# Attention slots on one core: the next head's queries and keys projected ahead of the sum over the values

## The diff under test

In a slot, TensorE does the projections of the next queries and keys straight behind the scores, and the sum over the values behind those. The ring's order, ScalarE's and VectorE's orders follow: ScalarE copies the high half of the queries behind the first exponential, that of the keys behind the third and that of z behind the fourth; VectorE makes the low half of the queries, then takes the last reciprocal, then makes the low halves of the keys and of z. In the slots with h == 14, the transposes of the next normalized input also come ahead of the sum over the values.

```diff
 def slot_uses(g):
     uses = [("s", g, n) for n in range(3)]
-    if g >= BEHIND:
-        uses.append(("z", g - BEHIND))
     if h == H - 2 and b < LAST:
         uses += [("ln", b + 1, k) for k in range(KT)]
     if ahead:
         uses += [("q", g + 1), ("k", g + 1)]
+    if g >= BEHIND:
+        uses.append(("z", g - BEHIND))
...
# ScalarE
                     act.activation(blk, blk, ACT.Exp, bias=neg_max[:, i:i + 1], scale=-1.0,
                                    accum_out=row_sum[:, n:n + 1]).then_inc(exp_done, 1)
-                    if g >= BEHIND and n == 2:
-                        hi(("z", g - BEHIND), zT[0][:, :])
-                if ahead:
-                    hi(("q", g + 1), qT[0][:, :], slope_scale(g + 1))
+                    if ahead and n == 0:
+                        hi(("q", g + 1), qT[0][:, :], slope_scale(g + 1))
+                    if ahead and n == 2:
+                        hi(("k", g + 1), kT[0][:, :])
+                if g >= BEHIND:
+                    hi(("z", g - BEHIND), zT[0][:, :])
                 half_hi(g, 0)
-                if ahead:
-                    hi(("k", g + 1), kT[0][:, :])
                 for n in range(1, TT):
                     half_hi(g, n)
...
# VectorE
                 dve.wait_ge(exp_done, g * TT + 3)
                 dve.reciprocal(row_inv[:, 0:3], row_sum[:, 0:3]).then_inc(inv_ready, 1)
-                if g >= BEHIND:
-                    lo(("z", g - BEHIND), [t[:, :] for t in zT])
-                dve.wait_ge(exp_done, g * TT + TT)
-                dve.reciprocal(row_inv[:, 3:4], row_sum[:, 3:4]).then_inc(inv_ready, 1)
                 if h == H - 2 and b < LAST:
                     dve.wait_ge(out_T_free, 16 * b + 16)
                     modulate("ln", b + 1, b + 2)
                 if ahead:
                     lo(("q", g + 1), [t[:, :] for t in qT], slope_scale(g + 1))
+                dve.wait_ge(exp_done, g * TT + TT)
+                dve.reciprocal(row_inv[:, 3:4], row_sum[:, 3:4]).then_inc(inv_ready, 1)
+                if ahead:
                     lo(("k", g + 1), [t[:, :] for t in kT])
+                if g >= BEHIND:
+                    lo(("z", g - BEHIND), [t[:, :] for t in zT])
                 if g > 0:
                     pT_lo(g)
...
# TensorE
                 scores(g)
-                if g >= BEHIND:
-                    attend(g - BEHIND)
                 if h == H - 2 and b < LAST:
                     turn_x("ln", b + 1, b + 2)
                 if h == H - 1 and ahead:
                     pe.wait_ge(hT_ready, KT * (b + 2))
                 if ahead:
                     project("q", wq, g + 1)
                     project("k", wk, g + 1)
+                if g >= BEHIND:
+                    attend(g - BEHIND)
```

## What the kernel has to compute

```python
mod = (_silu(c) @ wmod).reshape(8, 6, 1, -1)
sa, ca, ga, sb, cb, gb = (mod[:, n] for n in range(6))      # ga, gb then kept away from 0
h = _layernorm(x) * (1 + ca) + sa
x = x + ga * attention(h, Wq, Wk, Wv, Wo)
h = _layernorm(x) * (1 + cb) + sb
x = x + gb * ffn(h, w_gate, w_up, w_down)

# attention: x is (8, 512, 256), H = 16 heads of DH = 128
q, k, v = ((r @ W.T).reshape(b, s, H, DH) for W in (Wq, Wk, Wv))
scores = jnp.einsum('bqhd,bkhd->bhqk', q, k) / math.sqrt(DH)
scores = jnp.clip(scores, -1024.0, 1024.0) + alibi_mask      # causal, one slope a head
attn = jax.nn.softmax(scores, axis=-1)
z = jnp.einsum('bhqk,bkhd->bqhd', attn, v)
out = jnp.einsum('bqhd,ohd->bqo', z, Wo.reshape(d, H, DH))

# ffn: 256 -> 1024 -> 256
h = silu(x @ w_gate) * (x @ w_up)
out = sparsify_2to4(h) @ w_down                              # the 2 largest of each 4 are kept
```

## The kernel as it stood

| | |
|---|---|
| time, median of 3 runs | 1585.63 us (1584.87 to 1586.63) |
| the profiled execution: own time, span | 1580.33 us, 1578.3 us |
| granted TensorE clock, mean | 0.989 |
| TensorE (PE) busy | 1530.7 us, 97% |
| VectorE (DVE) busy | 1310.9 us, 83% |
| ScalarE (ACT) busy | 1132.5 us, 72% |
| GpSimd (POOL) busy | 979.3 us, 62% |

### One profiled run, no edit

How to read it: one execution, slowest core, us unless ns; L and a number is a source line. 1 busy time by engine, 2 the same in 40 slices (tenths; PEclk the granted TensorE clock), 3 DMA queues, 4 the chain that set the end, 5 groups by cost and what they waited for, 6 DMA issues and landing times. The chain is left out here.

```text
span 1578.3 us, 25677 instructions
## 1 busy us (share of the span) xinstructions
PE 1530.7 (97%) x8368; PEld 1333.7 (84%) x8368; DVE 1310.9 (83%) x2813; ACT 1132.5 (72%) x2517; POOL 979.3 (62%) x1220
## 2 busy tenths in 40 slices
PE   6899999999999999999999999999999889999997
PEld 5788888888888888888888888888888767888885
DVE  7788888888888888888888888888888748788876
ACT  5777787777777877777787778777777755555552
POOL 5566766776676667666766676677666734444454
PEclk9999999999999999999999999999999999999998
DMA  8454555456554645465555546554655630111100
GB/s 285 82 82 85 92 119 88 88 88 123 96 92 88 114 87 93 86 124 94 90 108 93 94 91 119 95 88 87 128 91 102 137 101 27 41 40 54 40 14 27
DMA packets 457013, 144.81 MB, mean 92 GB/s; under 512 B 435376, under 2 KB 447664, under 8 KB 456880
## 3 DMA queue, kind: packets, MB, share of 16 engines
q1 hardware_dynamic: 456880, 143.18, 46.5%
HBM read 25.70 MB, written 8.39 MB: 22 GB/s over the span
## 5 line engine op out<-in xcount | busy, mean ns | idle before, releaser
L406 POOL TENSOR_TENSOR half_lo<-probs,half_hi 128x512 f16<-128x512 f32 (+3 forms) x512 | 500.2, 1008 | 17.2 <-DMA turned_lo<-half_lo 15.3
L400 POOL TENSOR_SCALAR probs<-probs,row_inv 128x512 f32<-128x512 f32 (+3 forms) x512 | 265.6, 539 | 389.2 <-DVE row_inv L705 389.2
L509 ACT ACTIVATE probs<-probs,neg_max 128x512 f32<-128x512 f32 (+3 forms) x512 | 284.9, 557 | 273.0 <-DVE neg_max L702 272.4
L702 DVE CUSTOM_DVE_ANT_0 probs<-probs,key_rel 128x512 f32<-128x512 f32 (+3 forms) x512 | 270.4, 547 | 55.9 <-DVE probs L696 1.2
L696 DVE TENSOR_SCALAR probs<-ring 128x512 f32<-128x512 f32 (+1 forms) x384 | 227.3, 592 | 5.3 <-POOL half_lo L406 3.3
L476 ACT CAST half_hi<-probs 128x512 f16<-128x512 f32 (+3 forms) x512 | 207.7, 458 | 3.2 <-DMA turned_hi<-half_hi 1.6
L482 ACT ACTIVATE pT_hi<-turned_hi 128x1664 fp32r<-128x1664 f16 x128 | 204.4, 1597 | 2.0 <-DMA turned_hi<-half_hi 2.0
L1056 POOL TENSOR_TENSOR kept_lo<-hid,kept_hi 128x512 fp32r<-128x512 f32 x64 | 106.8, 1697 | 148.6 <-ACT kept_hi L1120 148.6
L683 DVE TENSOR_SCALAR pT_lo<-turned_lo 128x1664 fp32r<-128x1664 f16 x128 | 175.6, 1372 | 4.1 <-DMA turned_lo<-half_lo 3.9
L787 PE MATMUL ring<-kT_hi,qT_hi 128*128 128x512 f32 (+3 forms) x512 | 168.1, 328 | 6.2 <-DVE kT_lo L669 5.7
L860 PE MATMUL ring<-pT_lo,v_hi 128*128 128x512 f32 (+3 forms) x512 | 166.3, 325 | 0.0
(11 more groups left out here) (166 smaller groups left out, 4076.7 us busy)
## 6 DMA issues: line engine op xcount, KB each, us to landing
xin<-x SPq DMA_DIRECT2D x8, 512.0 KB, 4.7
out<-y_out SPq DMA_DIRECT2D x8, 512.0 KB, 2.9
attn_T<-out_T SPq DMA_DIRECT2D x7, 512.0 KB, 3.9
x<-x SPq DMA_DIRECT2D x7, 512.0 KB, 4.0
attn_in<-attn_T SPq DMA_DIRECT2D x7, 512.0 KB, 5.2
wq_raw<-wqT SPq DMA_DIRECT2D x4, 512.0 KB, 9.4
wk_raw<-wkT SPq DMA_DIRECT2D x4, 512.0 KB, 9.9
wv_raw<-wvT SPq DMA_DIRECT2D x4, 512.0 KB, 10.4
```

Source lines behind the costliest of these rows:

```text
L400: pool.tensor_scalar(blk, blk, row_inv[:, n:n + 1], PROB_SCALE, ALU.mult, ALU.mult).then_inc(probs_ready, 1)
L406: pool.tensor_tensor(half[1][:, cols], probs[:, AREA[i]:AREA[i] + WIDTH[i]], half[0][:, cols], ALU.subtract).then_inc(half_lo_ready, 1)
L509: act.activation(blk, blk, ACT.Exp, bias=neg_max[:, i:i + 1], scale=-1.0, accum_out=row_sum[:, n:n + 1]).then_inc(exp_done, 1)
L702: dve.tensor_tensor_reduce(blk, blk, key_rel[:, S - WIDTH[i]:S], -SLOPE[h], 3e38, ALU.add, ALU.min, neg_max[:, i:i + 1]).then_inc(max_read ...
```

## A guess before measuring

The prediction took TensorE as the limit and summed 1585.6 + 40 (z, every slot) + 12 (batch turns) + 3 (slots ahead of them) - 6 (old waits) = 1635 us. It forecast 1634 us, from 1608 to 1664, slower (chance 0.90).

## On the chip

The edit cost 2.8% of the run time.

| | before | after |
|---|---|---|
| time, median | 1585.25 us (1582.93 to 1586.63) | 1629.54 us (1627.58 to 1630.26) |
| ratio of the times | | 1.0278 (95% interval 1.0264 to 1.0291) |
| span of the profiled execution | 1578.3 us | 1627.8 us |
| granted TensorE clock, mean | 0.989 | 0.981 |

The change costs 44.3 us. Between the two profiled executions it is 49.5 us, because the one of the kernel before, at 1580.33 us, was 5 us shorter than its median; sums from the traces are too high by about that much. The attention accounts for nearly all of it: the last slot's scores start at 1245.94 us before and at 1295.34 us after, and from there to the end both take 332.4 us.

The account below looks back on a forecast made before the run.

Parts of the forecast that it names:

- both mechanisms that it named: In the attention: z made too late for the output projection in each slot, 40 us; longer TensorE waits between batches, 12 + 3 us.
- the turn of a batch: Seven places where TensorE waits for the next h's low half: about 12 us, plus 3 us in the slots just ahead.
- What bounds the kernel: Steady slots, 400 to 600 us: TensorE is the limit, busy 200.00 of 200.00 us; the change removes no matrix work.
- the range of 1.5 to 2.8 us: TensorE's idle at each of seven batch ends, with the queries directly behind the scores; about 12 us together.
- The chain through z: Each of 125 slots: z needs 1.54 us plus some 0.15, output projection due after 1.54 us; 0.32 us idle, 40 us.
- late start: Output projection in each slot: z comes some 0.15 us after it is due, for the hand-overs between engines.
- the first weight load: Output projection in each slot: TensorE's initial load of weights, hidden before the change, is exposed by about 0.17 us.
- What the change gives back: Old TensorE waits, for the keys' low halves early in the kernel and for the probabilities, go away: about 6 us.
- The way to the other side: ScalarE and VectorE run ahead, z's making hides behind the value projection: about 1581 us; chance of faster 0.06.

## Looking back

### Why the prediction was right in its sum and wrong in its parts

The prediction was 1634 us, slower, and 1629.54 us was measured. The direction was right, and both mechanisms that it named exist. The terms were not right, two costs at the turn of a batch were missing, and the total came out by luck, because the errors cancelled.

- **What bounds the kernel: right.** The prediction took TensorE as the limit of a steady slot, with no matrix work removed. Before, it is busy for 200.00 of 200 us. What the change cost is waits of TensorE, wider spacing behind them, and slower matmuls behind the longest of them.
- **The main cause is the turn of a batch, which the prediction put at 15 us.** With the old order put back in just the last two slots of seven batches, the kernel took 1598.6 us instead of 1629.54 us. With the old order put back in the other slots of these batches, it took 1619.59 us, 32.9 us above the kernel before, of which some 2 us belong to the last batch, also in the new order. So some 30 of the 44 us lie at the turns. In the slot h == 14 the transposes of the next input now follow the scores at once, ahead of GpSimd's last normalized tile: 0.95 us of wait, which the prediction does not have at all. In the same slot z's low half comes later than elsewhere, because VectorE modulates first: 0.73 us of idle, 0.99 us with the spacing around it, where the prediction had 0.32 + 0.43 = 0.75 us. In h == 15 the wait for h's low half is 1.76 to 1.86 us, as the range of 1.5 to 2.8 us said (before the change only two of the seven turns had one, of 0.47 and 0.36 us), but the cost behind it was left out:
- **The clock.** In five of seven turns the idle stretch of 1.8 to 1.9 us was followed by a granted clock that averaged 0.61 to 0.69 over 4 us, with matmuls of 512 columns 0.43 us apart, not 0.23: TensorE ran at its lower level of 1.2 GHz for most of it. From the trace that is 1.6 us in each such slot, 8 us in all; with seven spare matmuls in the wait the clock stayed at 1.00 in all seven turns, and 7.3 us of the loss came back (1623.69 us). The length of the idle stretch does not decide it alone: with the old order in the other slots, the clock fell in one turn of seven behind stretches just as long, and what makes the difference stays open. The Trainium skill, in "TensorE: Matmul & The Clock Gate", section "What's actually happening", tells of a gate with just two settings, 1.2 and 2.4 GHz, that follows how busy the array has been; by that rule, the trace agrees, 0.43 us for 512 columns being the lower of the two and 0.23 us the higher.
- **The wait in h == 15 is in part handed on.** The late transposes delay the queries. ScalarE waits 1.80 us to copy them and stands, in its fixed order, ahead of the second exponential; the reciprocal comes 7.13 us after the slot's start instead of the 5.1 to 5.9 us before the change; GpSimd starts later by as much, and its part of the low half of h is its last piece of work. With the old order in h == 14 alone the kernel took 1606.66 us, the reciprocal came at 5.35 us, and in five turns of seven TensorE waited 1.1 to 1.2 us instead of 1.8 to 1.9; in the other two it still waited 1.6 and 1.8 us.
- **The chain through z, in every slot: right mechanism, size 1.5 times too big per slot.** Between the sum over the values and the output projection that needs its result, only the value projection is left, and z's two halves take longer to make. The prediction gave 0.32 us a slot and 40 us over 125 slots: 0.15 us of late start and 0.17 us for the first weight load, which no longer hides. A plain slot grew from 9.37 to 9.58 us, 0.21 us. The late start is 0.09 us (the output projection starts 0.21 us behind the last matmul of the values, not 0.12), and the exposed weight load shows as 0.10 us (the second matmul starts 0.34 us behind the first, not 0.23). The rest of the predicted 0.15 us, some 0.05 us, is no wait: the first projection behind the sum over the values takes 0.05 us longer, which was the queries' (1.44 us, now 1.39) and is now the values' (1.43 us, and 1.48 with no wait behind it), so the output projection was due later than the prediction had it. With the output projection's passes on z's high half first, which takes VectorE's 0.69 us out of the chain, plain slots took 9.37 us again and the kernel 1609.97 us: the cause is shown. On the weight load, the Trainium skill says in "TensorE: Matmul & The Clock Gate", section "Architectural detail: the array is 16× 32×32, not 1× 128×128", that TensorE's queue can pull a weight load ahead of matmuls in flight. The trace agrees where there is no wait: before the change the output projection's first weight load starts 0.11 us ahead of its matmul, with the values' last matmul in flight (606.67 and 606.78). Where there is a wait it shows the other side: load and matmul both start at 607.63.
- **What the change gives back: 6 us predicted, some 9 us in the traces.** 112 plain slots at 0.21 us would be 23.5 us, and the traces show 14.5 us, so some 9 us of older waits and delays went away. They are worth having: with the old order at the turns and z's high half first everywhere, which keeps the new order in the plain slots, the kernel took 1571.16 us against 1586.69 us, a ratio of 0.9912. Of these 15.5 us the profiled executions show 9.5 us, the rest is unexplained, and the old order with z's high half first was not run beside it.
- **The way to the other side** was that the chain would hide behind the value projection (1581 us). It did not: in a plain slot ScalarE stood idle for 0.42 us and VectorE for 0.27 us waiting for z, so they had no more to give.

So the total says little about the steps. Like for like, with the 0.32 us of every slot put where the slots are, the prediction had 29.5 us in the plain slots (gains included) and 19.5 us at the turns; the traces have 14.5 and 34.6 us.

### What to carry to other kernels

When work moves ahead of a wait, list what it and the work it changes places with used to cover. Here the sum over the values, 1.86 us, had covered the wait for the transposes' input and for the low half of h, and the projections of the queries and keys, 2.8 us, had covered the making of z; only the last shows in every slot. Look at the rare slots as closely as at the plain ones: 14 of 128 held over two thirds of the loss. A consumer that needs a result in two halves should begin with the half that is ready first; and a cured wait may reappear at the next one (with z's high half first, TensorE waited 0.7 us less for z and 0.9 us more for the low half of h) unless the producer at the end of the chain is freed as well.

### What the runs showed of the hardware

- TensorE's granted clock fell behind short idle stretches, and the same length did not always do it. At full clock the projections of the queries and keys take 2.9 us together. With z's high half first, behind 2.8 us of idle, they took 4.4 us in all seven turns. In the changed kernel, behind 1.8 to 1.9 us, they took 4.0 to 4.5 us in five of seven turns; with the old order in all slots but the turns and the last batch, behind the same 1.8 to 1.9 us, in one of seven. With the old order in h == 14 alone they were slow behind 1.6 and behind 1.8 us, and not behind 1.1 to 1.2 us (five turns).
- The clock can be held by work that nobody needs: seven matmuls of 512 columns in each of the seven waits, into a bank that is overwritten later, brought back 7.3 us, with the granted clock at 1.00 behind all seven.
- A wait ahead of a weight load costs TensorE about 0.1 us in a spacing that no idle column shows: the first two matmuls behind it stand 0.34 us apart instead of 0.23 (the output projection, medians of 84 plain slots).
